# A four-block kernel: the third weight pair's rounding moved into the state loop, later pairs two steps later, expert rows gathered before the last pair is scaled, and the front reordered

**Profiler page.** The page is one execution under the profiler, slowest core; times in us unless marked ns, Lnnn a source line. Parts: engine busy times, 40 slices in busy tenths (PEclk is TensorE's granted clock), DMA queues, the critical chain, the costliest instruction groups (busy, mean ns, idle before and its releaser), DMA issues. The chain is left out here.

```text
span 408.1 us, 5273 instructions
## 1 busy us (share of the span) xinstructions
PE 285.1 (70%) x1750; PEld 220.2 (54%) x1750; DVE 358.2 (88%) x543; ACT 175.6 (43%) x280; POOL 177.9 (44%) x125
## 2 busy tenths in 40 slices
PE   4967994235959997988898865378591088885860
PEld 3546464113759987988898743266240046653550
DVE  2998895999999995999799999999899977998625
ACT  2559266360862663874676620034315024443300
POOL 3453650881434342242434283165017773258750
PEclk9988985555898998999999965589596579998795
DMA  7834910015104561742731131020001141002228
GB/s 225 274 127 162 265 14 2 26 64 193 55 0 154 207 218 66 256 168 93 259 104 51 42 114 51 1 79 0 2 0 46 45 105 39 2 22 73 81 68 276
DMA packets 36251, 41.09 MB, mean 101 GB/s; under 512 B 4168, under 2 KB 31873, under 8 KB 36226
## 3 DMA queue, kind: packets, MB, share of 16 engines
q1 hardware_dynamic: 33986, 35.51, 27.5%
q0 software_dynamic: 2240, 5.26, 3.8%
HBM read 31.56 MB, written 9.72 MB: 101 GB/s over the span
## 5 line engine op out<-in xcount | busy, mean ns | idle before, releaser
L1277 DVE TENSOR_TENSOR_SCAN early<-early 128x1024 f32<-128x1024 f32 x27 | 61.7, 2284 | 0.0
L577 PE MATMUL psum<-bc,sel 96*128 96x512 bf16 x64 | 27.8, 443 | 32.4 <-DVE early L1284 20.7
L671 PE MATMUL psum<-xdT,ring 128*128 128x160 f32 x256 | 46.0, 306 | 4.5 <-ACT hT L1010 4.3
L684 PE MATMUL psum<-hT,ring 128*128 128x160 f32 x256 | 47.0, 310 | 2.6 <-ACT xdT L1014 2.4
L1284 DVE TENSOR_TENSOR early<-psum,early 128x1024 f32<-128x1024 f32 x32 | 38.7, 1210 | 7.4 <-PE psum L586 6.6
L586 PE MATMUL psum<-identf,early 128*128 128x128 f32 x256 | 40.3, 310 | 5.9 <-DVE early L1284 5.9
L671 PEld LDWEIGHTS psum<-xdT,ring 128*128 128x128 f32 x256 | 40.0, 194 | 6.0 <-ACT hT L1010 4.8
L586 PEld LDWEIGHTS psum<-identf,early 128*128 128x128 f32 x256 | 36.4, 163 | 10.5 <-DVE early L1284 6.3
L684 PEld LDWEIGHTS psum<-hT,ring 128*128 128x128 f32 x256 | 39.5, 197 | 3.9 <-ACT w13T L940 2.8
L1269 DVE TENSOR_TENSOR early<-psum,du 128x1024 f32<-128x1024 f32 x32 | 38.8, 1214 | 0.0
L1663 POOL TENSOR_TENSOR wv<-wv,wm 128x1024 f32<-128x1024 f32 x10 | 21.3, 2134 | 36.4 <-DVE wm L1255 32.1
(11 more groups left out here) (272 smaller groups left out, 664.7 us busy)
## 6 DMA issues: line engine op xcount, KB each, us to landing
ring<-in_L_ffn_wi_dram SPq DMA_DIRECT2D x8, 1024.0 KB, 8.1
ring<-in_L_ffn_wo_dram SPq DMA_DIRECT2D x8, 1024.0 KB, 6.8
wraw<-in_L_ffn_w_dram SPq DMA_DIRECT2D x7, 512.0 KB, 3.7
early<-in_L_ffn_w_dram SPq DMA_DIRECT2D x5, 512.0 KB, 3.4
ring<-chosen_out SPq DMA_DIRECT2D x8, 256.0 KB, 5.1
routed<-zeros SPq DMA_DIRECT2D x1, 1290.0 KB, 16.6
dispatched<-zeros SPq DMA_DIRECT2D x1, 1280.0 KB, 5.5
expert_rows<-erow SPq DMA_DIRECT2D x5, 256.0 KB, 2.2
```

The lines of the kernel that those rows point to most:

```text
L577: nc.tensor.matmul(bank, sel[:, n if which == "B" else NS + n, :], bc3[:, h * HALF:(h + 1) * HALF], start=True, stop=True).then_inc(bc_v.f ...
L671: mm = nc.tensor.matmul(hidden.bank[:, j * CAP:(j + 1) * CAP], ring_wi[e % 2][:, c, i * P:(i + 1) * P], xdT[:, c, e * CAP:(e + 1) * CAP], ...
L684: mm = nc.tensor.matmul(outputs.bank[:, c * CAP:(c + 1) * CAP], ring_wo[e % 2][:, k, c * P:(c + 1) * P], hT[:, e % 2, k, :], start=(k == 0 ...
L1277: v.tensor_tensor_scan(flat(hst[s % 2]), flat(dA[s % NDA]), flat(dbu[s % 2]), 0.0, ALU.mult, ALU.add).then_inc(scan_done, 1)
```

**Starting point.**

- median of 3 runs: 408.42 us (407.8 to 409.87)
- profiled execution, own time: 410.16 us
- span of its trace: 408.1 us
- granted TensorE clock, mean: 0.83
- busy: VectorE, TensorE, GpSimd, ScalarE: 358.2, 285.1, 177.9, 175.6 us
- VectorE, 27 of the scans L1277: 61.7 us, 2284 ns each, no idle time before them
- VectorE, second products L1284, x32: 38.7 us; idle before them 7.4 us, 6.6 of it ended by TensorE L586
- ScalarE, the table copy `sel` L968: 3.63 us, at 32.66 us
- TensorE, products of the gate L617: 57.22 to 63.96 us
- GpSimd, 8 gathers of expert rows L1701: 236.3 to 249.5 us

**Task.**

```
x = x + attention(layernorm(x), ctx_1024, Wq, bq, Wk, bk)      # 4 x 256 rows of 256; softmax over 256
x = x + moe_top1(layernorm(x), gate_weight, wi, wo)            # 8 experts, capacity 160, gelu, f32
# state space block, on layernorm(x) as the gate z:
u = silu(conv4(in_proj(ctx_1024)) + conv_b)
delta = softplus(dt_proj(x_proj(u)[:8]) + dt_proj_b);  B, C = x_proj(u)[8:24], [24:40]
state = state * exp(delta * A) + delta * u * B;  y = sum_n state_n * C_n      # 16 states, scan over 256
x = x + (y + D * u) * silu(z)
# last block: shared expert and top-2 of 8 experts, with rows and weights rounded in blocks of 32:
scale = 2 ** clip(floor(log2(max|w|)) - 8);  q = float8_e4m3(clip(w / scale, -448, 448)) * scale
x = x + shared(x) + sum_top2(experts(q(rows), q(w13), q(w2)))
```

**Modification.** Pairs 0 and 1 stay in the front. Pair 2 is scaled and its grid made in the front; it is put on the grid by GpSimd behind the scatters, and clipped, restored, transposed and copied in the loop. Pairs 3 to 9 begin two steps later (steps 4, 8, ... 28); pair 9's grid is made behind the loop's norm. GpSimd gathers the expert rows before it scales pair 9, and not behind. In the front GpSimd waits for the first norm before it scales pair 0 and for two normalized attention blocks before it goes on; TensorE does the step sizes among the input states and all gate rows behind them; ScalarE makes `sel` in two halves later, takes the step sizes before the token copies and copies pair 1 after the Ln; VectorE does the softplus sums around the gate's small operations.

```diff
--- before.py
+++ after.py
@@ -370,7 +370,8 @@
         EARLY = 4
         XD_FIRST = 4
         WEARLY, WLATE = 3, 2
-        WFIRST, WEVERY, WLAG = 2, 4, 5
+        WFRONT = WEARLY - 1
+        WFIRST, WEVERY, WLAG = 4, 4, 5
         AFTER = 20
         LOOP_LAST = PAIRS_W - WLATE - 1
         SLOTS_PE = (E0 + 1) * IC
@@ -561,14 +562,12 @@
                         mm = nc.tensor.transpose(bank[:, o:o + P], tok[:, 2 * b + t, c * P:(c + 1) * P], identf[:])
                 mm.then_inc(early_a.filled, 1)
 
+            step_sizes(0)
             input_states(0)
+            step_sizes(1)
             input_states(1)
-            gate_rows(0)
-            gate_rows(1)
-            step_sizes(0)
-            gate_rows(2)
-            gate_rows(3)
-            step_sizes(1)
+            for b in range(B):
+                gate_rows(b)
 
 
             def spread(s, which):
@@ -638,10 +637,9 @@
             weights_transposed(1, early_a)
             pe.wait_ge(hot_ready, 1)
             ranks(early_v.take(pe, "rank0"), hotb, False).then_inc(early_v.filled, 1)
-            weights_transposed(2, early_a)
             pe.wait_ge(first_a.emptied, len(first_a.turn))
             pe.wait_ge(bc_ready, 1)
-            pe.wait_ge(sel_ready, 1)
+            pe.wait_ge(sel_ready, 2)
             pe.wait_ge(early_a.emptied, len(early_a.turn))
             pe.wait_ge(early_v.emptied, len(early_v.turn))
             spread(0, "B")
@@ -696,7 +694,7 @@
                 mm.then_inc(hid_a.filled, 1)
 
             s = EARLY
-            done_rows, done_w = 0, WEARLY
+            done_rows, done_w = 0, WFRONT
             for k in range(SLOTS_PE):
                 e, i = divmod(k, IC)
                 while s < steps_before(k + 1):
@@ -941,10 +939,10 @@
 
             nc.scalar.copy(ipwT, empty(first_a, "ipwT")[:, 0:EC * P].rearrange("p (c e) -> p c e", c=EC)).then_inc(first_a.emptied, 1)
             soft(0)
+            soft(1)
             act.wait_ge(ld["cb"], 16)
             act.wait_ge(ld["cw"], 16)
             last_tap(0, 0)
-            soft(1)
             last_tap(1, 0)
             K40 = DR + 2 * NS
             src = empty(first_a, "small")
@@ -964,8 +962,6 @@
             last_tap(1, 1)
             take_lnxT(2)
             take_lnxT(3)
-            act.wait_ge(fold_ready, 1)
-            nc.scalar.copy(sel[:], fold[:].unsqueeze(2).to_broadcast([96, 32, P])).then_inc(sel_ready, 1)
             take_attT(2)
             take_attT(3)
             take_w(0, early_a)
@@ -973,6 +969,8 @@
                 uu = u[:, :, h * HALF:(h + 1) * HALF]
                 act.wait_ge(early_v.emptied, early_v.count(f"conv{EC - 1}{h}"))
                 nc.scalar.activation(uu, uu, ACT.Silu).then_inc(u_ready, 1)
+            act.wait_ge(fold_ready, 1)
+            nc.scalar.copy(sel[:, 0:16, :], fold[:, 0:16].unsqueeze(2).to_broadcast([96, 16, P])).then_inc(sel_ready, 1)
             for h in range(NHALF):
                 take_dtlo(h)
 
@@ -984,19 +982,18 @@
                     nc.scalar.activation(pw[:, c, h * HALF:(h + 1) * HALF], src, ACT.Abs, bias=dtb[:, c:c + 1]).then_inc(abs_ready, 1)
                     nc.scalar.activation(pre[:, c, h * HALF:(h + 1) * HALF], src, ACT.Relu, bias=dtb[:, c:c + 1]).then_inc(first_a.emptied, 1)
 
+            take_step_sizes(0)
+            take_step_sizes(1)
             for b in range(B):
-                if b == 2:
-                    take_step_sizes(0)
                 nc.scalar.copy(tokT[:, :, b * S:(b + 1) * S], four(empty(early_a, f"tokT{b}"))).then_inc(early_a.emptied, 1)
-            take_step_sizes(1)
-            take_w(1, early_a)
             act.wait_ge(abs_ready, EC * NHALF)
             nc.scalar.activation(pw[:], pw[:], ACT.Exp, scale=-1.0).then_inc(w_ready, 1)
+            act.wait_ge(w1_ready, 1)
+            nc.scalar.activation(du[:], delta[:], ACT.Ln).then_inc(ln_ready, 1)
             act.wait_ge(shift_ready, 1)
             nc.scalar.activation(r8[1][:], r8[1][:], ACT.Exp).then_inc(gexp_ready, 1)
-            act.wait_ge(w1_ready, 1)
-            nc.scalar.activation(du[:], delta[:], ACT.Ln).then_inc(ln_ready, 1)
-            take_w(2, early_a)
+            take_w(1, early_a)
+            nc.scalar.copy(sel[:, 16:32, :], fold[:, 16:32].unsqueeze(2).to_broadcast([96, 16, P])).then_inc(sel_ready, 1)
             for s in range(EARLY + AHEAD):
                 decay(s)
             for g in range(ST // 2):
@@ -1297,11 +1294,11 @@
             normed()
             row_max(0)
             row_max(1)
+            normalize(0)
             weight_grids(0)
-            normalize(0)
+            normalize(1)
             dve.wait_ge(ld["cw"], 16)
             other_taps(0, 0, 1)
-            normalize(1)
             row_max(2)
             row_max(3)
             weight_clip(0)
@@ -1345,6 +1342,12 @@
                 return t.unsqueeze(2).to_broadcast([P, TT, E0])
 
 
+            dve.wait_ge(w_ready, 1)
+            dve.wait_ge(first_a.emptied, first_a.count("dt11"))
+            v.tensor_scalar(delta[:], pw[:], 1.0, None, ALU.add).then_inc(w1_ready, 1)
+            dve.wait_ge(w1_ready, 1)
+            link(v.scalar_tensor_tensor(pw[:], delta[:], 1.0, pw[:], ALU.subtract, ALU.subtract))
+
             dve.wait_ge(consts, 1)
             lg, sh, val, hot, rk = (r8[i][:] for i in range(5))
             top, low, ssum, prob, pos, slot, keep, tmp = (r1[i][:] for i in range(8))
@@ -1353,9 +1356,7 @@
             first_hot(val, hot, low, lg, top)
             v.tensor_copy(hotb[:], hot).then_inc(hot_ready, 1)
             v.tensor_tensor(sh, lg, wide(top), ALU.subtract).then_inc(shift_ready, 1)
-            dve.wait_ge(w_ready, 1)
-            dve.wait_ge(first_a.emptied, first_a.count("dt11"))
-            v.tensor_scalar(delta[:], pw[:], 1.0, None, ALU.add).then_inc(w1_ready, 1)
+            link(v.tensor_tensor(pw[:], pre[:], pw[:], ALU.subtract))
             src = empty(early_v, "rank0")[:, 0:TT * E0].rearrange("p (t e) -> p t e", t=TT)
             v.tensor_tensor(rk, hot, src, ALU.mult).then_inc(early_v.emptied, 1)
             dve.wait_ge(early_v.emptied, early_v.count("rank0"))
@@ -1367,22 +1368,16 @@
             link(v.tensor_scalar(tmp, keep, -float(FAR), float(FAR), ALU.mult, ALU.add))
             v.tensor_tensor(slot_u[:], slot, tmp, ALU.add).then_inc(slot_ready, 1)
             v.tensor_scalar(from_u[:], slot, float(SLOTS - 1), None, ALU.min).then_inc(slot_ready, 1)
-            weight_clip(2)
-            dve.wait_ge(w1_ready, 1)
-            dve.wait_ge(gexp_ready, 1)
-            link(v.tensor_reduce(ssum, sh, AX, ALU.add))
-            link(v.reciprocal(prob, ssum))
-            link(v.tensor_tensor(w0[:], prob, keep, ALU.mult))
-
-
-            link(v.scalar_tensor_tensor(pw[:], delta[:], 1.0, pw[:], ALU.subtract, ALU.subtract))
-            link(v.tensor_tensor(pw[:], pre[:], pw[:], ALU.subtract))
             dve.wait_ge(ln_ready, 1)
             link(v.tensor_tensor(delta[:], pw[:], du[:], ALU.add))
             for j in range(NDA):
                 ins = v.memset(dA[j].rearrange("p c (b l) -> p (c b) l", b=2)[:, :, 0:1], 0.0)
             ins.then_inc(delta_ready, 1)
             v.tensor_tensor(du[:], delta[:], u[:], ALU.mult).then_inc(du_ready, 1)
+            dve.wait_ge(gexp_ready, 1)
+            link(v.tensor_reduce(ssum, sh, AX, ALU.add))
+            link(v.reciprocal(prob, ssum))
+            link(v.tensor_tensor(w0[:], prob, keep, ALU.mult))
             dve.wait_ge(du_ready, 1)
 
             def expert_rows(first, last):
@@ -1402,6 +1397,10 @@
                 new, scaled, rounded = begins_at(s), begins_at(s - 1), begins_at(s - 3)
                 if rounded == LOOP_LAST:
                     rounded = None
+                if scaled == LOOP_LAST:
+                    scaled = None
+                if s == WFIRST:
+                    rounded = WFRONT
                 if s >= 1:
                     read(s - 1)
                 if 2 <= s + 1 < STEPS and s >= 1:
@@ -1426,6 +1425,7 @@
                     moments(expert_rows(TT // 2, TT))
                 if s == STEPS - 1:
                     normed()
+                    weight_grids(LOOP_LAST)
 
             products = [late_v.of(f"zT{b}") if b < BH else ssm_yT[:, b - BH, :] for b in range(B)]
             for b in range(B + 2):
@@ -1649,7 +1649,7 @@
                 g.tensor_tensor(rstd[:], vare[:], mhalf[:], ALU.pow).then_inc(rstd_ready, 1)
 
             def w_ring(j):
-                return early_a if j < WEARLY else hid_a if j < PAIRS_W - WLATE else pair_a
+                return early_a if j < WFRONT else hid_a if j < PAIRS_W - WLATE else pair_a
 
             def weight_scaled(j):
                 pool.wait_ge(wscale_ready, j + 1)
@@ -1675,16 +1675,18 @@
                 g.tensor_tensor(blocks(w_out[own(j)]), blocks(w_low[own(j)]), spread(wsc[:, j % 2, 1, :]), ALU.mult).then_inc(wq_ready, 1)
 
             inverse_root(0)
+            pool.wait_ge(tok_ready, TT)
             weight_scaled(0)
```

(19 more changed lines are left out.)

**Outcome.** New time over old: 0.974, so faster.

The kernel after took 397.99 us (median of 4 runs, 396.64 to 399.26) against 408.31 us before: ratio 0.974, 95% interval 0.9697 to 0.9784. The span of the profiled execution is 397.2 us against 408.1. The prediction said 397.0 us, and a loop that begins at about 71 us. The two traces are of single executions, of 410.16 and 399.26 us, each a little above its kernel's median.

What follows compares the result with a forecast made beforehand. VectorE was taken to bound the kernel from about 20 us: 6.2 us idle, 7.0 stretched and 0.4 arithmetic make 13.6, less about 1 for the first clip and 1 in the loop, given as 11.4: 397.0 us, range 393.5 to 403.5.

Steps and rivals of the forecast that it cites:

- VectorE bounds the kernel from 20 us on, and an earlier loop moves everything behind.: Whole kernel: VectorE works almost without a break from 83.4 to 269 us, so starting the state loop earlier moves everything behind.
- Three instructions of VectorE were stretched by GpSimd, 7.0 us.: Front: normalizations, a subtraction and a tiny product regain 3.8 + 1.8 + 1.4 us as GpSimd's work waits or moves.
- All 6.2 us of idle time go, less 1 us of new waiting.: Front: VectorE's waits for mixing products (1.7), gate product (1.3) and softplus exponential (3.2) vanish; first clip waits about 1 us.
- the sum for the front, 12.6 us: Front: 6.2 us idle, 7.0 stretched and 0.4 for the third pair's clip, less about 1 us new waiting.
- The step sizes ahead of the token copies and the later selector bring TensorE's chain up to the gate 3.6 to 5 us sooner and end the waits.: Front: ScalarE's new order brings attention copies, and with them TensorE's chain up to the gate, about 3.6 to 5 us sooner.
- The wait of 1.7 us for the mixing products is one that the change removes.: Front: VectorE's 1.7 us idle wait for TensorE's mixing products, counted within the 6.2 us that should go.
- The loop gives 1 us back.: State loop: 1 us taken off for the returning clip (0.4 us) and dispatch scatters ending about 3 us later against the loop.
- The way to the other side: gathers too late for the steps that read them.: State loop: later pairs push expert-row gathers (13 us on GpSimd) and TensorE returns the gain as waiting, 409 us; slower 0.03.

**Why the prediction was right, and where its reasons were not.**

The time was right: 397.0 us forecast, 397.99 measured. The main cause is that VectorE begins the 32-step state loop 12.8 us sooner (70.61 us against 83.44), because the reordered front takes waits and stretched instructions away from it. The reordered front with the weight pairs handled as before took 400.26 us, the weight pairs moved without it 409.65 against 408.57 for the kernel before beside it. Two parts of the reordering are shown one by one: without GpSimd's wait for the attention the kernel took 401.89 us, and with ScalarE's copy of weight pair 1 back ahead of the softplus exponential 402.17.

- *VectorE bounds the kernel from 20 us on, and an earlier loop moves everything behind.* It held: the last block took 141.3 us in both traces.
- *Three instructions of VectorE were stretched by GpSimd, 7.0 us.* It held, to the size. The two normalizations went from 4.45 to 0.62 us, the subtraction from 2.49 to 0.68, the tiny product from 1.61 to 0.17. With GpSimd's wait for the attention taken out again, and nothing else, the normalizations took 4.45 us again. The page "SBUF — State Buffer" of the Trainium skill, section "Who interferes with whom", says that a VectorE instruction with two SBUF inputs contends with a GpSimd instruction that reads SBUF, that one in a mode that takes both of VectorE's ports contends with GpSimd too, and that whoever issues first has the shared ports for its whole instruction while the other stands still. The traces agree: the subtraction, with two SBUF inputs, took 2.49 us and not 0.68 behind a GpSimd instruction of 2.19 us, and when VectorE was first, with a sum of 2.28 us, GpSimd's instruction of 1.91 us took 3.89.
- *All 6.2 us of idle time go, less 1 us of new waiting.* This was too much. By the tables of waits VectorE's idle time in the front fell by 3.0 us (13.3 to 10.3) and not by 5.2: 1.1 us for the exponential stayed, 0.6 us for ScalarE's first exponentials and 1.3 us for a transfer of raw weights are new, the wait for x was 0.9 us shorter, and the first clip waited 1.1 us, as foreseen. The stretched instructions gave 9.4 us and not 7.0, since two were not counted: the first norm (4.17 to 2.58 us) and one rounding of the input states (1.14 to 0.42). That the sum for the front, 12.6 us, came out at 12.8 is these two errors cancelling, which is luck. The sum also has a small slip: 12.6 less 1 for the loop is 11.6, not 11.4, which makes 396.8 us.
- *The step sizes ahead of the token copies and the later selector bring TensorE's chain up to the gate 3.6 to 5 us sooner and end the waits.* This step failed, though the gate's products did begin 5.0 us sooner (52.25 us against 57.22). With the step sizes put back alone they began at 51.04 us, the kernel took 398.75 us, and the exponential ended when it does in the kernel after (56.29 us against 56.25). With the selector put back alone they began at 52.74 us and the kernel took 399.1 us. With GpSimd's wait for the attention taken out they began at 54.87 us: the attention normalized without GpSimd beside it is worth 2.6 of the 5.0 us, the selector's place 0.5. As for the exponential, the edit that counts was not named: ScalarE's copy of weight pair 1 went behind it. In the kernel before, ScalarE stood idle for 5.6 us in front of that copy, for transposes that TensorE did behind 6.74 us of gate products. ScalarE and, under it, TensorE in that trace:

```profile
64.86 1.01 ACT L940 COPY w13T<-psum 128x1024 bf16<-128x1024 bf16 x1 [5.61 <-PE psum L510]
...
67.19 1.91 ACT L994 ACTIVATE hT<-hT 128x2048 f32<-128x2048 f32 x1
```

```profile
57.22 3.11 PE L617 MATMUL psum<-gwT,early 128*128 128x8 f32 x15
59.76 4.20 PE L617 MATMUL psum<-gwT,early 128*128 128x8 f32 x19
63.81 1.01 PE L510 MATMUL psum<-identb,wqb 128*128 128x128 bf16 x8
```

With the copy alone put back ahead of the exponential the kernel took 402.17 us, and VectorE waited 6.9 us for the exponential. The chain was gate products, transposes, copy, exponential, softplus; I had followed it only to the exponential.

- *The wait of 1.7 us for the mixing products is one that the change removes.* Not shown. It is absent as well where only the weight pairs were changed and the front had its old order; there those products took 5.40 us at a granted clock of 1.00, and in the kernel before 6.80 us at 0.79. So at least in these two executions the wait went with the clock.
- *The loop gives 1 us back.* It gave 1.9. Three scans begin on top of a GpSimd instruction and lose 0.45, 1.56 and 1.25 us, and the clip costs 0.4; 1.5 us less idle time makes up for part. With the weight pairs handled as before, in the same front, the loop was 3.8 us shorter and no scan was stretched; the three scans and the clip are 3.7 of that. A kernel with the collisions alone removed was not tried.
- *The way to the other side: gathers too late for the steps that read them.* It did not happen: VectorE has no wait for a gathered row in the loop, and its wait for TensorE there fell from 6.6 to 5.1 us.

**What to carry to other kernels.**

Follow a wait back through every engine's written order before you say what ends it: the instruction that held the exponential was a copy that nobody needed for long, standing ahead of it and waiting for a third engine. Compare an instruction's duration with that of its twins in the same trace; one that is longer than they are, and ends with an instruction of GpSimd or about its own length behind one, hides a wait that no table of idle time shows. When work is moved away from such a collision, look at what it meets where it goes: here the moved pair won 4.8 us ahead of the loop and gave 3.8 of them back inside it. And a sum that comes out right is no proof of its terms: here a wait reckoned too large and a stretch reckoned too small cancelled.

**What the runs showed of the hardware.**

The gate's 32 small f32 products took 6.74 us in the kernel before and 3.64 in the kernel after. The granted clock of the kernel before in those stretches (columns: stretch, its length, TensorE's busy time and instructions, clock, DMA share, GB/s):

```profile
54.00:56.00 2.00, 2.00 (x11) 1.00 0.00 0
56.00:58.00 2.00, 2.00 (x9) 0.88 0.00 0
58.00:60.00 2.00, 2.00 (x11) 0.50 0.00 0
```

TensorE had been busy without a pause from 36.9 us when its clock fell from 2.4 to 1.2 GHz, about 0.3 us after the gate's products began at 57.22 us. In the kernel after they ran from 52.25 to 55.9 us at 1.00, and the clock fell behind them:

```profile
54.00:56.00 2.00, 2.00 (x22) 1.00 0.03 8
56.00:58.00 2.00, 0.35 (x7) 0.62 0.00 0
```

In the kernel after with the step sizes put back in their old place it fell at 52 us, and the same products took 6.15 us; the loop began at 70.63 us all the same, so in the new order those products are off VectorE's path. In the kernel before they are on it. So part of the 12.8 us (up to 3.1, the difference of the two durations, as far as the softplus chain hung on them) is that a slow stretch of TensorE's clock no longer lies on the path; where it falls moved from run to run, and none of the experiments controls it.
